# An attention block in fp32 on one core: channels kept on the partitions, inputs laid out on the host

**Profile.** The page is one execution under the profiler, slowest core; times in us unless marked ns, Lnnn a source line. Parts: engine busy times, 40 slices in busy tenths (PEclk is TensorE's granted clock), DMA queues, the critical chain, the costliest instruction groups (busy, mean ns, idle before and its releaser), DMA issues.

```text
span 63.5 us, 1497 instructions
## 1 busy us (share of the span) xinstructions
PE 58.0 (91%) x473; PEld 56.6 (89%) x473; DVE 48.5 (76%) x161; ACT 43.7 (69%) x129; POOL 35.3 (56%) x65
## 2 busy tenths in 40 slices
PE   2999999997999999999999999999999999999630
PEld 2999899985998999999999999999999999998420
DVE  1006769989999997969889998598999699887220
ACT  0266069865979888895779999397679797686400
POOL 4880063658479589667591565980856334269000
PEclk9999999999999999999999999999999999999999
DMA  0775973100000000000000000020021100202222
GB/s 0 232 223 83 293 233 100 31 5 0 0 0 15 5 0 0 0 0 10 0 5 0 0 0 0 0 88 5 0 83 43 39 0 0 83 0 88 88 88 83
DMA packets 4568, 3.05 MB, mean 48 GB/s; under 512 B 1104, under 2 KB 4560, under 8 KB 4560
## 3 DMA queue, kind: packets, MB, share of 16 engines
q1 hardware_dynamic: 3984, 2.69, 14.3%
q10 hardware_dynamic: 576, 0.26, 1.5%
HBM read 1.90 MB, written 1.05 MB: 47 GB/s over the span
## 4 chain that ended last, share of the span: by engine, by line
PE 81%; DVE 9%; issue 3%; ACT 2%; ACTq 0%; DVEq 0%
PE bank L976 11%; PE bank L935 9%; PE bank L937 8%; PE bank L936 8%; PE bank L874 7%; PE bank L1030 7%; PE bank L967 6%; PE bank L1012 6%; PE bank L952 4%; DVE hT L661 4%; PE bank L1018 3%; PE bank L1005 3%; PE bank L983 3%; PE bank L1023 2%; PE bank L881 2%
## 5 line engine op out<-in xcount | busy, mean ns | idle before, releaser
L874 PE MATMUL bank<-rest 128*128 128x256 f32 (+1 forms) x28 | 7.6, 397 | 1.3 <-DVE rest L733 1.3
L320 POOL TENSOR_TENSOR q<-q,q_inv 128x256 f32<-128x256 f32 x8 | 5.0, 624 | 6.5 <-DVE q_inv L720 6.3
L976 PE MATMUL bank<-vals,probsT 128*128 128x129 f32 x64 | 8.4, 274 | 0.0
L976 PEld LDWEIGHTS bank<-vals,probsT 128*128 128x128 f32 x64 | 7.8, 191 | 0.0
L304 POOL TENSOR_TENSOR hT_lo<-hT,hT_hi 128x256 fp32r<-128x256 f32 x7 | 5.2, 736 | 4.5 <-ACT hT_hi L428 3.9
L315 POOL TENSOR_TENSOR q<-q,q_max 128x256 f32<-128x256 f32 x8 | 5.0, 622 | 4.8 <-DVE q_max L712 4.8
L439 ACT ACTIVATE probs<-bank,neg_smax 128x256 f32<-128x256 f32 x16 | 6.7, 478 | 0.3 <-DVE neg_smax L678 0.2
L874 PEld LDWEIGHTS bank<-rest 128*128 128x128 f32 x28 | 5.7, 275 | 1.3 <-DVE rest L733 1.3
L597 DVE BATCH_NORM_STATS2 stats<-bank 128x6 f32<-128x256 f32 x8 | 3.3, 425 | 4.4 <-PE bank L881 4.4
L326 POOL TENSOR_TENSOR y_all<-x,y_bias 128x256 f32<-128x256 f32 x8 | 5.8, 734 | 0.6 <-DVE y_bias L654 0.6
L310 POOL TENSOR_TENSOR x_all<-x_all,val_bias 128x256 f32<-128x256 f32 x8 | 5.8, 735 | 0.0
(11 more groups left out here) (129 smaller groups left out, 201.1 us busy)
## 6 DMA issues: line engine op xcount, KB each, us to landing
out_y<-y_all SPq DMA_DIRECT2D x8, 128.0 KB, 1.9
x_all<-in_x SPq DMA_DIRECT2D x3, 256.0 KB, 4.0
x_all<-in_x SPq DMA_DIRECT2D x2, 128.0 KB, 2.5
w<-in_L_conv_w_qkv SPq DMA_DIRECT2D x1, 192.0 KB, 3.9
wq_s<-in_L_conv_wq ACTq DMA_DIRECT2D x1, 64.0 KB, 2.6
wk_s<-in_L_conv_wk ACTq DMA_DIRECT2D x1, 64.0 KB, 2.7
wv_s<-in_L_conv_wv ACTq DMA_DIRECT2D x1, 64.0 KB, 3.6
wo_s<-in_L_conv_wo ACTq DMA_DIRECT2D x1, 64.0 KB, 3.7
```

Source lines behind the costliest of these rows:

```text
L874: pe.matmul(rest_ps[:, 0:width], rest[:, 0:P], rest[:, 0:width], start=True, stop=True)
L976: m = pe.matmul(att_ps[:, j, :], probsT[:, b % RING, k, j * P:(j + 1) * P], vals[:, b, k, :], start=(k == 0), stop=(k == J - 1))
```

**Old kernel.**

| | before |
|---|---|
| time, median of 2 | 65.18 us (64.95 to 65.4) |
| profiled execution, own time | 65.27 us |
| its span in the trace | 63.5 us |
| TensorE busy | 58.0 us (91%), 473 instructions |
| VectorE busy | 48.5 us (76%), 161 |
| ScalarE busy | 43.7 us (69%), 129 |
| GpSimd busy | 35.3 us (56%), 65 |
| granted TensorE clock | 1.0 throughout |

**Task.**

```python
def layer0(x):                       # (8, 16, 16, 128)
    h = group_norm(x, scale, bias)   # 32 groups of 4 channels
    q, k, v = h @ wq + bq, h @ wk + bk, h @ wv + bv
    attn = softmax(q @ k.T * C ** -0.5)          # per image, 256 x 256
    return (attn @ v) @ wo + bo + x

def layer1(x):                       # 8 heads of 16 channels
    q, k, v = split(x @ w_qkv + b_qkv)
    q = softmax(q, axis=channels_of_a_head)
    k = softmax(k, axis=positions)
    out = (q @ (k.T @ v)) @ w_out + b_out        # per head
    return x + out * sigmoid(gamma) + beta
```

**Modification.** The host hands over x as (image, channel, position), wq, wk and wv transposed, the vectors as columns of one matrix and the weights in three tensors; the output is turned back on the host. On the device channels are on the partitions in x, x1 and y. The transposes of x, x1 and of the weights are gone. Group statistics are spread over a small matrix, summed over a group by one product, and aggregated by `bn_aggr` with the sets of images (0), (1), (2, 3), (4, 5), (6, 7). The exp sums the probabilities itself (`accum_out`), and they are divided before they are transposed, on GpSimd for seven images and on VectorE for one. Biases are columns, and `sigmoid(gamma)` is applied in the last sum instead of to the weights. `x1T_lo` moves from VectorE to GpSimd. There is a bank table per kind of product instead of one bank for each kind, and the order of images in the later stages is another. The resting matmuls shrink from 28 to 9.

```diff
-            def x_transposes(b): ...          # 2 per image
-            def qk_transposes(): ...
-            def wv_transpose(): ...
-            def x1_transposes(b): ...         # 2 per image
-    STAT_SETS = [(0, 2), (2, 4), (4, 8)]
+    STAT_SETS = [(0, 1), (1, 2), (2, 4), (4, 6), (6, 8)]
+            def spread_stats(n):                                          # VectorE
+                dve.tensor_tensor(spread[:, a:z, :, :], stats[:, a:z, :].unsqueeze(2).to_broadcast([P, z - a, GC, 6]),
+                                  place[:, :].unsqueeze(1).unsqueeze(3).to_broadcast([P, z - a, GC, 6]), ALU.mult)
+            def gather(n):                                                # TensorE
+                pe.matmul(banks[GATHER_PS[n]][:, 0:(z - a) * GC * 6], same_group[:, :],
+                          spread[:, a:z, :, :].rearrange("p b s k -> p (b s k)"), start=False, stop=True)
+            def group_stats(n):                                           # VectorE
+                    g = dve.bn_aggr(mv[:, b, :], banks[GATHER_PS[n]][:, first:first + GC * 6])
             def h_norm(b):
-                dve.tensor_scalar(hT[:, b, :], xT_all[:, b, :], neg_mean[:, b:b + 1], gn_a[:, b:b + 1],
-                                  ALU.add, ALU.mult).then_inc(h_ready, 1)
+                dve.scalar_tensor_tensor(out=hT[:, b, :], in0=xT_all[:, b, :], scalar=mv[:, b, 0:1],
+                                         in1=gn_a[:, b:b + 1].to_broadcast([P, L]), op0=ALU.subtract, op1=ALU.mult)
             def s_exp(b):
                 for j in range(J):
-                    e = act.activation(probs[:, b % RING, j, :], s_ps(b)[:, j, :], ACT.Exp, bias=neg_smax[:, b, j:j + 1])
+                    e = act.activation(probs[:, b, j, :], full(S_PS[b])[:, j, :], ACT.Exp, bias=neg_smax[:, b, j:j + 1],
+                                       accum_out=s_sum[:, b, j:j + 1])
+            def normal_probs(b):                                          # GpSimd
+                for j in range(J):
+                    p = pool.tensor_scalar(probs[:, b, j, :], probs[:, b, j, :], s_inv[:, b, j:j + 1], None, ALU.mult)
             def att_product(b):
-                for j in range(J):
-                    for k in range(J):
-                        m = pe.matmul(att_ps[:, j, :], probsT[:, b % RING, k, j * P:(j + 1) * P], vals[:, b, k, :],
-                                      start=(k == 0), stop=(k == J - 1))
+                for k in range(J):
+                    m = pe.matmul(wide(ATT_PS[b]), vals[:, b, k, :], probsT[:, b, k, :], start=(k == 0), stop=(k == J - 1))
-            def x1_rows(b):     # reciprocal of the sums, then per half:
-                    r = dve.scalar_tensor_tensor(out=x1[:, b, j * C:(j + 1) * C], in0=att_ps[:, j, 0:C],
-                                                 scalar=inv_sum[:, b, j:j + 1], in1=x_all[:, b, j * C:(j + 1) * C],
-                                                 op0=ALU.mult, op1=ALU.add)
+            def x1_sum(b):
+                dve.scalar_tensor_tensor(out=x1T[:, b, :], in0=wide(ATT_PS[b]), scalar=v_bias[:, :], in1=xT_all[:, b, :],
+                                         op0=ALU.add, op1=ALU.add)
-            def x1T_low(b):     # VectorE, from PSUM
+            def x1T_low(b):     # GpSimd, from SBUF
+                pool.tensor_tensor(x1T_lo[:, b, :], x1T[:, b, :], x1T_hi[:, b, :].bitcast(F32), ALU.subtract)
+            def x1_plus_bias(b):
+                pool.tensor_scalar(y_all[:, b, :], x1T[:, b, :], y_bias[:, :], None, ALU.add)
             def y_product(b):
-                for j in range(J):
-                    m = pe.matmul(y_ps[:, j * C:(j + 1) * C], qT[:, b, j * P:(j + 1) * P], m_s[:, b, :],
-                                  start=True, stop=True)
+                pe.matmul(wide(Y_PS[b]), m_s[:, b, :], qT[:, b, :], start=True, stop=True).then_inc(y_done, 1)
```

More of the change, by code:

```diff
@@ L49, in build @@
[L49 to L54, removed]
+        same_group = sb("same_group", [P, P])
+        same_head = sb("same_head", [P, P])
+        place = sb("place", [P, GC])
+        neg_half = sb("neg_half", [P, J])
+        added_eps = sb("added_eps", [P, J, GC, J, 3])
@@ L59, in build @@
[L59 to L63, removed]
+        a_full = sb("a_full", [P, C])
         a_hi = sb("a_hi", [P, C], F32R)
         a_lo = sb("a_lo", [P, C], F32R)
-        fold = sb("fold", [P, 2])
-        a_bias = sb("a_bias", [P, 1])
@@ L68, in build @@
         wvo = sb("wvo", [P, C])
[L69 to L82, removed]
+        bq_scaled, a_bias, v_bias, sig_e, sig_d, sig, y_bias0, y_bias = (
+            sb(n, [P, 1]) for n in ("bq_scaled", "a_bias", "v_bias", "sig_e", "sig_d", "sig", "y_bias0", "y_bias"))
@@ L110, in build @@
         m_s = sb("m_s", [P, B, C])
[L111 to L125, removed]
@@ L188, in build @@
-        ctx_done, ctx_ready, m_done, m_ready, y_done, y_ready = (
-            sem(n) for n in ("ctx_done", "ctx_ready", "m_done", "m_ready", "y_done", "y_ready"))
-        stored = sem("stored")
-        def after(eng, signal, b):
-            eng.wait_ge(signal, b + 1)
+        y_all = sb("y_all", [P, B, L])
+        banks = [ctx.enter_context(nc.psum_tensor(f"bank{n}", [P, 512], F32)) for n in range(8)]
+        STAT_SETS = [(0, 1), (1, 2), (2, 4), (4, 6), (6, 8)]
+        A_PS, AB_PS, WVO_PS, VB_PS, YB_PS = 1, 6, 3, 3, 5
@@ L218, in _ @@
             load_x(2)
[L219 to L220 removed]
             load_x(3)
             load_x(4)
[L223 to L234 removed]
+            load_x(5)
+            load_x(6)
+            load_x(7)
+            sp.dma_start(one_s[:, :], w_one).then_inc(one_in, 16)
+            sp.wait_ge(y_ready, 1)
+            store(4)
+            sp.wait_ge(y_ready, 2)
+            store(3)
+            sp.wait_ge(y_ready, 3)
+            store(1)
+            sp.wait_ge(y_ready, 4)
+            store(0)
+            sp.wait_ge(y_ready, 5)
+            store(2)
+            sp.wait_ge(y_ready, 6)
+            store(5)
+            sp.wait_ge(y_ready, 7)
+            store(7)
+            sp.wait_ge(y_ready, 8)
+            store(6)
             sp.wait_ge(stored, 16 * B)
@@ L238, in _, with squares @@
         def _(pool):
-            def square(t, side, first, signal):
+            def squares(t, side, first, signal):
                 v = t[:, :].rearrange("p (g s) -> p g s", s=side)
@@ L329, in _ @@
-            constants()
+            make_ident()
+            pool.wait_ge(ident_ready, 1)
+            make_groups()
+            pool.wait_ge(groups_ready, 1)
+            make_eps()
+            pool.wait_ge(eps_ready, 1)
+            make_heads()
+            pool.wait_ge(sig_exp, 1)
+            sigmoid_plus()
+            scale_bq()
+            pool.wait_ge(a_hi_ready, 1)
+            a_low()
+            pool.wait_ge(mv_ready, 1)
             set_rstd(0)
-            v_bias_rows()
+            pool.wait_ge(mv_ready, 2)
@@ new lines, in _ @@
+            h_low(0)
+            pool.wait_ge(mv_ready, 3)
+            set_rstd(2)
+            pool.wait_ge(h_hi_ready, 2)
+            h_low(1)
+            pool.wait_ge(mv_ready, 4)
+            set_rstd(3)
+            pool.wait_ge(h_hi_ready, 3)
+            h_low(3)
+            pool.wait_ge(h_hi_ready, 4)
+            h_low(2)
+            pool.wait_ge(mv_ready, 5)
+            set_rstd(4)
+            pool.wait_ge(h_hi_ready, 5)
+            h_low(4)
+            pool.wait_ge(h_hi_ready, 6)
@@ new lines, in _ @@
+            pool.wait_ge(s_inv_ready, 4)
+            normal_probs(4)
+            pool.wait_ge(s_inv_ready, 5)
+            normal_probs(5)
+            pool.wait_ge(s_inv_ready, 6)
+            normal_probs(3)
+            pool.wait_ge(x1T_ready, 2)
+            x1_plus_bias(1)
+            pool.wait_ge(s_inv_ready, 7)
+            normal_probs(7)
+            pool.wait_ge(x1T_hi_ready, 2)
+            x1T_low(1)
+            pool.wait_ge(x1T_ready, 3)
+            x1_plus_bias(2)
+            pool.wait_ge(s_inv_ready, 8)
@@ new lines, in _ @@
+            normal_probs(6)
+            pool.wait_ge(x1T_ready, 4)
+            x1_plus_bias(5)
+            pool.wait_ge(x1T_hi_ready, 3)
+            x1T_low(2)
+            pool.wait_ge(x1T_hi_ready, 4)
+            x1T_low(5)
+            pool.wait_ge(qmax_ready, 1)
+            q_shift(1)
+            pool.wait_ge(x1T_ready, 5)
+            x1_plus_bias(4)
+            pool.wait_ge(x1T_hi_ready, 5)
+            x1T_low(4)
+            pool.wait_ge(qmax_ready, 2)
+            q_shift(2)
+            pool.wait_ge(qinv_ready, 1)
@@ new lines, in _ @@
+            q_normal(1)
+            pool.wait_ge(x1T_ready, 6)
+            x1_plus_bias(3)
+            pool.wait_ge(qmax_ready, 3)
+            q_shift(5)
+            pool.wait_ge(x1T_hi_ready, 6)
+            x1T_low(3)
+            pool.wait_ge(qinv_ready, 2)
+            q_normal(2)
+            pool.wait_ge(qmax_ready, 4)
+            q_shift(4)
+            pool.wait_ge(x1T_ready, 7)
+            x1_plus_bias(6)
```

(433 more changed lines are left out.)

1208 lines of the change are left out of this document (436 added, 772 removed).

**Predicted.** TensorE was taken to bound the middle, VectorE and the group norm's dependences the head. Terms: 65.2 - 3.5 - 3.0 + 1.5 + 0.5 = 60.7 us, perhaps another 1 less, stated as 59.9, range 56.8 to 63.2.

**Outcome.** New time over old: 1.067, so slower.

| | before | after |
|---|---|---|
| time, median | 65.56 us (64.95 to 66.76) | 70.77 us (69.48 to 71.26) |
| ratio | | 1.067, 95% interval 1.058 to 1.076 |
| span of the profiled execution | 63.5 us | 69.0 us |
| TensorE busy | 58.0 us, 473 instructions | 60.1 us, 379 |
| VectorE busy | 48.5 us | 44.4 us |

The change made the kernel 6.7% slower; 59.9 us had been forecast.

A forecast was written before the change was run, and what follows sets the result against it.

The forecast's parts named there:

- TensorE bounds the middle: Middle, 30 to 40 us: TensorE was busy 10.00 of 10 us, VectorE 8.85 and ScalarE 8.97, so TensorE sets the time.
- loses about 3.5 us with the transposes: TensorE, all eight images: dropping the x and x1 transposes saves 8 x 0.44 = about 3.5 us.
- attention products kept their length: TensorE's attention products: weights and moving side swap, the columns stay the same, so 0.89 us a product stays.
- near 42 us: GpSimd's total: loses 5.8 us, gains two probability multiplications and one x1T_lo an image, ends near 42 us busy.
- The rival named: GpSimd's column multiplications take over 1.2 us each, 22 operations, about 55 us busy, time about 67; slower overall given 0.03.
- any slower outcome: Whole kernel: chance of ending slower put at 0.03, against 0.93 for faster and 0.04 for the same.
- those stand in the head, where TensorE waits anyway: Head: most resting matmuls and the weight transposes go, from a place where TensorE waits anyway.
- The head was to be 3 us earlier: Head: the first normalised image starts at 6.7 us instead of 9.69, 3 us earlier.
- 3.0 - 1.5 - 0.5 = 1 us net: Head: 3.0 us gained, 1.5 given back in idle TensorE while VectorE keeps up, 0.5 for gather products.
- The sum came to 60.7: Whole kernel: 65.2 - 3.5 - 3.0 + 1.5 + 0.5 = 60.7 us.
- another 1 for fewer resting matmuls and free banks: Whole kernel: fewer resting matmuls and free bank assignment may give another 1 us beyond the 60.7.

**Why the prediction was wrong.**

The main cause of the slowdown is GpSimd: its new multiplications of the probabilities, and its bias additions that the change rewrote from two tensors to a tensor and a column, cost 0.926 us per 256 elements, and its program became the path from 25.5 to 50.9 us. With these operations alone written as tensor_tensor with a broadcast operand the kernel took 63.7 us instead of 70.8, less than the 65.3 of the kernel before beside it (ratio 0.975, interval 0.966 to 0.985). The second cause is TensorE's pace in the head, which the missing resting matmuls halved until about 18 us. With them back alone the kernel took 68.8 us; on top of the cheaper GpSimd form they took it from 63.7 to 61.1.

- TensorE bounds the middle, and loses about 3.5 us with the transposes. The work did shrink: attention products kept their length (0.87 us against 0.89 for an image) and the transposes are gone. But it did not bound the changed kernel: TensorE was idle for 3.1 of the 10 us from 30 to 40 us, 2.6 of them in one wait for GpSimd. The saving shows where GpSimd's form and the resting matmuls are both repaired: TensorE was busy 54.3 us instead of 58.0, 3.7 less, and full again from 20 to 50 us.
- GpSimd was put near 42 us, "short of the bound". This is the step that failed, twice. The size: the forecast gave multiplications by a column the price of a broadcast multiply, 0.62 us, and said itself that no row prices them; they take 0.926, and GpSimd's total is 49.6 us. Nor does 42 come out of the rows: 35.3 - 5.8 + 14 x 0.62 + 8 x 0.73 is 44. That the kernel with the cheaper form has 41.5 is luck, since there one operation of 512 elements (1.04 us) does for two of 256 and the additions fall from 0.73 to 0.61. And the use of the total: 49.6 of 69 us still looks short of a bound, but of 25.6 us between 25.3 and 50.9 GpSimd was busy 25.43, as the new work of all images falls there. A bound has to be sought in a stretch; the prediction did that for TensorE and VectorE, and not for the engine that got the new work.
- The rival named was this mechanism, at a price of over 1.2 us an operation, 55 us busy and 67 us of time. It came true at a lower price and with a longer time, where any slower outcome had been given a chance of 0.03: 0.926 us was enough. Some 1.5 to 2 us of that time are the slow head's. Busy time gained is not the price; the multiplications of three images in a row (5.4 us from 28.9 us), an addition and a fourth image's multiplications stood ahead of the low part of x1 for which TensorE then waited 2.6 us.
- Most resting matmuls go, "but those stand in the head, where TensorE waits anyway", and the sum credits their going with part of 1 us. Wrong, in size and in sign. They were what brought TensorE to its upper level: before, a 256-column matmul took 0.12 us at 7 us; after, it took 0.21 until 17.3 us although TensorE was busy, mostly with small products (24 or 48 columns, single columns) at first. In all three kernels with 28 of them again the fast pace held by 11 us, in all four with 9 it came between 15.6 and 18. With 28 the first x1 came 2.6 us earlier, worth 1.5 to 2.0 us in the changed kernel; where GpSimd's form was repaired too it came 1.6 us earlier, worth that in the span of the profiled execution and 2.6 by the medians. The Trainium skill, page TensorE: Matmul & The Clock Gate, section "What's actually happening", has the two levels and ties them to how busy TensorE has recently been. The traces here agree on the levels by their 0.21 and 0.12 us. What they count as busy does not show the tie: from 8.5 to 18.3 us TensorE was busy 9.80 of 9.80 us, and almost all of that at the lower level.
- The head was to be 3 us earlier, at 6.7 us. The first normalised image started at 7.50 instead of 9.69: 2.2 us. The direction held; the slow clock then used the gain up, and the first x1 was ready at 24.8 us, where the kernel before summed its first at 22.2. With the resting matmuls and the cheaper GpSimd form it was summed at 22.4, and TensorE was idle for 5.3 us of its span against 5.5 before. So even there hardly any of the 3.0 - 1.5 - 0.5 = 1 us net that the head was to give arrived; VectorE was busy 9.93 of the 10 us from 10 to 20 us.
- The sum came to 60.7, and another 1 for fewer resting matmuls and free banks was taken off it: that is 59.7 and not 59.9, a slip that changes nothing. With both losses repaired the kernel took 61.1 us, inside the range of 56.8 to 63.2. But of its terms only the 3.5 us of the transposes is borne out there, by 3.7 us less work for TensorE; the head's net 1 us is not seen, and what the free assignment of banks gave was not measured.

The Trainium skill, page GPSIMD Engine Reference, section "Engine selection", calls operations with one input on GpSimd roughly line-rate and those with two about half as fast as VectorE. For two tensors the traces come near it: the low part of x1 took GpSimd 0.73 us and VectorE, in the kernel before, 0.42. They disagree for one tensor and a column: 0.926 us on GpSimd, slower than its operations with two tensors, where VectorE in the kernel before took 0.41 us for its first normalised image, of the same size and with two columns (0.555 on average). The measurement decides.

What stays open: why two executions of the kernel with probabilities on VectorE, broadcast bias and 28 resting matmuls took 68.9 us and the others 63.2; and why TensorE's faster pace sets in at different moments (about 15.6, 16.7, 17.3 and 18 us) in four kernels whose TensorE program in the head is the same. The operations in which they differ start after 22 us, so it is not the edits. It is worth up to 0.8 us in the first x1, and that much of the 7.0 us of the broadcast form may be chance.

**What to carry to other kernels.**

When work moves to an engine, price it by a row of the same instruction form and shape; where there is none, measure it first, as the form alone (column scalar or broadcast tensor) decided here between 6.7% slower and 2.5% faster. Then place the work in the stretch where it falls and ask whether the engine is full there, not whether its total is below the span. Before matmuls that seem to be idle filler are taken out of a head, look at the distance of starts of the real ones behind them: "busy" does not tell half pace from full, and here neither did the granted clock.

**What the runs showed of the hardware that had not been expected.**

- GpSimd, 128x256 fp32: multiplication or addition with a column as scalar 0.926 us; the addition with the column as a broadcast tensor 0.614 us, and the multiplication of 128x512 in that form 1.04 us; two full tensors 0.73 us. It matters along which axis the operand repeats: the kernel before added a 128x128 tensor repeated over the two halves of an image, and that took 0.735 us, as much as two full tensors.
- On VectorE the broadcast multiplication of 128x512 took 0.69 us, against 1.85 us for two scalar ones on GpSimd.
- TensorE ran at 1.2 GHz, by its 0.21 us per 256 columns, to about 18 us, though the granted clock of that stretch is recorded as 1.00.
- A starved TensorE can lose its clock: from 30 to 40 us, busy 6.7 to 6.9 of 10 us, it had a granted clock of 0.93, and of 0.83 in the kernel with more resting matmuls; with GpSimd repaired it stayed at 1.00. No price of it is shown. The chain there is GpSimd's alone, and of the executions of the kernel after four kept a mean of 1.00; two of them took 69.5 and 69.9 us, but the other two 70.6 and 70.9, as long as those with 0.97.
